# Attention preparation merged into the attention block, with index scores first, rotary queries made per tile, and weights loaded and folded elsewhere

### What is the reference?

```python
def attn(x, W_dkv, W_uk, W_uv, W_dq, W_uq, W_qr, W_kr, W_out, idx_wq, idx_wk, idx_w, raw_delta):
    c_kv = x @ W_dkv                                      # 32 wide
    q_i = (x @ idx_wq).reshape(B_, L_, 4, 64)
    k_i = x @ idx_wk
    s_i = jax.nn.relu(jnp.einsum('bthd,bsd->bths', q_i, k_i))
    I = jnp.einsum('bths,h->bts', s_i, idx_w)
    I = jnp.where(local[None], jnp.inf, I)                # last 64 keys always kept
    I = jnp.where(causal[None], -jnp.inf, I)
    _, idx = jax.lax.top_k(I, 96)
    key_c = (c_kv @ W_uk)[bi, idx].reshape(B_, L_, kk, 8, 64)
    value = (c_kv @ W_uv)[bi, idx].reshape(B_, L_, kk, 8, 64)
    c_q = x @ W_dq                                        # 64 wide
    query_c = (c_q @ W_uq).reshape(B_, L_, 8, 64)
    delta = -2.0 * jnp.pi * jax.nn.sigmoid(raw_delta)
    angles_q = jnp.arange(L_)[:, None] * theta[None, :] + delta
    query_r = _pope((c_q @ W_qr).reshape(B_, L_, 8, 32), angles_q)   # softplus, then rotation
    key_r = _pope((x @ W_kr)[bi, idx], angles_k)
    scores = (q_c . k_c + q_r . k_r) * 96 ** -0.5
    out = softmax(scores) @ v
    return out.transpose(0, 2, 1, 3).reshape(B_, L_, 512) @ W_out

def ffn(h, router_w, shared_gate_w, shared_up_w, shared_down_w, gate, up, down):   # 64 experts, top 8
    top_scores, top_idx = jax.lax.top_k(jax.nn.sigmoid(h @ router_w), 8)
    top_w = top_scores / (jnp.sum(top_scores, axis=-1, keepdims=True) + 1e-09)
    shared = (silu(h @ shared_gate_w) * (h @ shared_up_w)) @ shared_down_w
    routed = sum over all experts of (silu(h @ gate[e]) * (h @ up[e]) * mask[e]) @ down[e]
    return shared + routed

x = x + 0.5 * ffn(layernorm(x)); x = x + attn(layernorm(x)); x = x + 0.5 * ffn(layernorm(x))
```

### Which lines change?

The preparation block is gone. A `Setup` object loads the small attention weights behind the expert loads of the first FFN, takes the sigmoid and the sines of the rotation angle there, and loads the four up and output weights at the start of the attention block. The scale of keys and values is now taken from a bound, the column norms of the key weights, instead of from the largest value. One attention block normalises the tokens, makes the index keys, folds the weights between the transposes and the index keys, and enters the pipeline. The key projection, its softplus and the half-precision table come after the index scores of the first tile, the rotation tables and rotated keys are made by POOL, and the rotated keys are turned just before the first tile's attention. Rotary queries are no longer stored: per tile, one matmul of 512 columns (before, 256) makes both query parts, and ACT and POOL make the softplus, one tile earlier than the queries were made before. Exp and Ln now use one table set, loaded by name. In both FFNs half of the normalised tiles are written by DVE instead of ACT, the sigmoids of the router run chunk by chunk, and the last router logits go ahead of the first gate and up products. The temporary tiles lie in parts of `hot` that the pipeline uses later.

```diff
+def ln_subtract(dve, x, xn, moments, g, normed):
+    for t in range(4 * g + 2, 4 * g + 4):
+        last = dve.tensor_scalar(xn[:, t, :], x[:, t, :], moments[:, t, 0:1], moments[:, t, 4:5],
+                                 ALU.subtract, ALU.mult)
+    last.then_inc(normed, 1)
 def ln_scale(act, x, xn, moments, g, scaled, normed):
     act.wait_ge(scaled, g + 1)
-    for t in range(4 * g, 4 * g + 4):
+    for t in range(4 * g, 4 * g + 2):
         last = act.activation(xn[:, t, :], x[:, t, :], ACT.Identity, scale=moments[:, t, 4:5], bias=moments[:, t, 2:3])
     last.then_inc(normed, 1)
...
+            if setup is not None:
+                setup.first_loads(sp)
...
+                setup.loads(sp)
...
+            def affinity(c):
+                act_e.wait_ge(logits_out, c + 1)
+                act_e.activation(aff[:, 4 * c:4 * c + 4, :], lg[:, 4 * c:4 * c + 4, :], ACT.Sigmoid).then_inc(
+                    affinity_ready, 1)
             for c in range(NC):
                 ln_root(act_e, moments, varied, rooted, c)
                 ln_scale(act_e, x, xn, moments, c, scaled, normed)
-                if c >= 1:
+                if 1 <= c < 3:
                     transposed(c - 1)
-                if c >= 2:
-                    logits_copied(c - 2)
-            transposed(NC - 1)
-            logits_copied(NC - 2)
-            logits_copied(NC - 1)
-            for c in range(NC):
-                act_e.wait_ge(logits_out, c + 1)
-                act_e.activation(aff[:, 4 * c:4 * c + 4, :], lg[:, 4 * c:4 * c + 4, :], ACT.Sigmoid).then_inc(
-                    affinity_ready, 1)
+            logits_copied(0)
+            transposed(2)
+            logits_copied(1)
+            affinity(0)
+            affinity(1)
+            transposed(3)
+            logits_copied(2)
+            affinity(2)
+            logits_copied(3)
+            affinity(3)
+            if setup is not None:
+                setup.angle(act_e)
...
+                setup.sines(act_e)
...
                 logits(c - 1)
+            logits(NC - 1)
             pe.wait_ge(split_done, 2)
-            pe.wait_ge(xT_split, 1)
-            up_step(0, 0, 0, 0)
-            logits(NC - 1)
-            for c in range(1, NC):
+            for c in range(NC):
                 pe.wait_ge(xT_split, c + 1)
                 up_step(0, c, c, c)
...
-    a_tasks, v_tasks, c_tasks = [], [], []
+    a_tasks = [("xT", c) for c in range(NC)] + [("kiT", c) for c in range(NC)]
+    v_tasks, c_tasks = [], []
...
+            if i == -1 and p == 4:
+                a_tasks += [("keyT", c) for c in range(NC)]
+            if p == 4 and 0 <= nn < NT:
+                a_tasks.append(("cq", nn))
             if p == 4 and m < NT:
                 a_tasks.append(("qi", m))
-            if p == 4 and 0 <= n < NT:
-                a_tasks.append(("qabs", n))
+            if p == 4 and 0 <= nn < NT:
+                a_tasks.append(("qabs", nn))
             if p == 4 and m < NT:
                 a_tasks += [("score", m, s, h) for s in range(len(halves(m))) for h in range(IDX_HEADS)]
+            if i == -4 and p == 4:
+                a_tasks += [("kn", h) for h in range(2)]
...
+            setup.brief_loads(sp)
             for i in range(-4, NT):
                 n = i + 1
+                if i == -2:
+                    sp.wait_ge(pads, 1)
+                    for b in range(B):
+                        sp.dma_start(cpad[b, 0:64, :], key3[0:64, b, 32:64]).then_inc(cstored, 16)
+                    sp.wait_ge(a_emptied, A_AT[("kn", 1)] + 1)
+                    for b in range(B):
+                        sp.dma_start(cpad[b, 64:64 + L, :].rearrange("(n p) c -> p n c", p=128),
+                                     val[:, TILES * b:TILES * (b + 1), 0:C]).then_inc(cstored, 16)
+                if i == -1:
+                    sp.wait_ge(cstored, 64)
...
             def queries(n, k):
                 if k == 0:
-                    pool.wait_ge(muq_loaded[n % 2], 16 * (n // 2 + 1))
-                    if n >= 1:
-                        pool.wait_ge(a_emptied, A_AT[("QT", n - 1, 1)] + 1)
-                dst = QN[:, :, 32 + 32 * k:64 + 32 * k]
-                rotate(dst, muq[n % 2], TILES * k + place(n)[1], HEADS).then_inc(q_rotated, 1)
+                    pool.wait_ge(qsoft_step, 3 * n + 3)
+                    pool.tensor_tensor(muq[n % 2][:, :, :], muq[n % 2][:, :, :], qsoft[:, :, :],
+                                       ALU.add).then_inc(muq_ready, 1)
+                    pool.wait_ge(muq_ready, n + 1)
+                    if n >= 2:
+                        pool.wait_ge(a_emptied, A_AT[("QT", n - 2, 1)] + 1)
+                dst = QN[n % 2][:, :, 32 + 32 * k:64 + 32 * k]
+                rotate(dst, muq[n % 2], qtrig, TILES * k + place(n)[1], HEADS).then_inc(q_rotated, 1)
                 pool.wait_ge(q_rotated, 2 * n + k + 1)
...
+            def keys():
+                pool.wait_ge(val_ready, 1)
+                pool.tensor_copy(key3[:, :, 0:C], val[:, :, 0:C])
+                for b in range(B):
+                    n = slice(TILES * b, TILES * (b + 1))
+                    co, si = trig[:, 0:TILES, 0, :], trig[:, 0:TILES, 1, :]
+                    m1, m2 = val[:, n, C:C + Q4], val[:, n, C + Q4:]
+                    for out, m, a in ((0, m1, co), (1, m2, si), (2, m1, si), (3, m2, co)):
+                        last = pool.tensor_tensor(turn[out], m, a, ALU.mult)
+                    link(last)
+                    pool.tensor_tensor(key3[:, n, 64:80], turn[0], turn[1], ALU.subtract)
+                    link(pool.tensor_tensor(key3[:, n, 80:96], turn[2], turn[3], ALU.add))
+                pool.sem_inc(key_ready, 1)
+            pool.memset(key3[:, :, 32:64], 0.0).then_inc(pads, 1)
+            pool.memset(keyT[:, :, 0:64], 0.0).then_inc(pads, 1)
+            setup.rotations(pool)
+            keys()
...
+            def key_parts(h):
+                key = ("kn", h)
+                ps = ring(key)[:, :].rearrange("p (n c) -> p n c", c=64)
+                eight = slice(8 * h, 8 * h + 8)
+                act.wait_ge(a_filled, A_AT[key] + 1)
+                act.activation(val[:, eight, 0:C], ps[:, :, 0:C], ACT.Copy, scale=scale[:, 0:1])
+                act.activation(above[:, eight, :], ps[:, :, C:], ACT.Relu, scale=scale[:, 0:1])
+                act.activation(soft[:, eight, :], ps[:, :, C:], ACT.Abs).then_inc(a_emptied, 1)
+            def query_parts(nn):
+                key = ("qabs", nn)
+                ps = ring(key)[:, :].rearrange("p (a h c) -> p a h c", a=2, c=C)
+                act.wait_ge(a_filled, A_AT[key] + 1)
+                if nn >= 1:
+                    act.wait_ge(muq_ready, nn)
+                if nn >= 2:
+                    act.wait_ge(q_rotated, 2 * (nn - 1))
+                act.activation(qsoft[:, :, :], ps[:, 1, :, :], ACT.Abs).then_inc(qsoft_step, 1)
+                act.activation(muq[nn % 2][:, :, :], ps[:, 1, :, :], ACT.Relu)
+                act.activation(QN[nn % 2][:, :, 0:C], ps[:, 0, :, :], ACT.Copy).then_inc(a_emptied, 1)
+            def query_soft(nn):
+                act.wait_ge(qsoft_step, 3 * nn + 1)
+                act.activation(qsoft[:, :, :], qsoft[:, :, :], ACT.Exp, scale=-1.0).then_inc(qsoft_step, 1)
+                act.wait_ge(qsoft_step, 3 * nn + 2)
+                act.activation(qsoft[:, :, :], qsoft[:, :, :], ACT.Ln, bias=1.0).then_inc(qsoft_step, 1)
+            setup.bound_root(act)
+            for g in range(NT // 4):
+                ln_root(act, moments, varied, rooted, g)
+                ln_scale(act, x, xn, moments, g, scaled, normed)
+                if g >= 1:
+                    empty(("xT", g - 1), xnT[:, (g - 1) * 512:g * 512], ring(("xT", g - 1))[:, :])
+            act.preload_act_table_set("natural_log_exp_and_others")
+            empty(("xT", 3), xnT[:, 3 * 512:], ring(("xT", 3))[:, :])
+            setup.turned_out(act, RV)
+            for c in range(NC):
+                empty(("kiT", c), kiT[:, c * 512:(c + 1) * 512], ring(("kiT", c))[:, :])
+            setup.folded_out(act, RV)
...
+            def key_values():
+                dve.wait_ge(kn_soft, 1)
+                dve.scalar_tensor_tensor(val[:, :, C:], soft, scale[:, 0:1], above, ALU.mult, ALU.add).then_inc(val_ready, 1)
+                dve.wait_ge(val_ready, 1)
+                link(dve.tensor_copy(ctab[:, :, 0, :], val))
+                dve.tensor_tensor(ctab[:, :, 1, :], val, ctab[:, :, 0, :], ALU.subtract).then_inc(ctab_ready, 1)
+            setup.bound(dve, RV[0])
+            for g in range(NT // 4):
+                ln_statistics(dve, link, x, stats, moments, g, varied)
+                if g >= 1:
+                    ln_finish(dve, link, moments, g - 1, rooted, scaled)
+                    ln_subtract(dve, x, xn, moments, g - 1, normed_too)
+            ln_finish(dve, link, moments, NT // 4 - 1, rooted, scaled)
+            ln_subtract(dve, x, xn, moments, NT // 4 - 1, normed_too)
```

(170 more changed lines are left out.)

432 lines of the change are left out of this document (88 added, 344 removed).

### Where does the old version spend its time?

How to read it: one execution, slowest core, us unless ns; L and a number is a source line. 1 busy time by engine, 2 the same in 40 slices (tenths; PEclk the granted TensorE clock), 3 DMA queues, 4 the chain that set the end, 5 groups by cost and what they waited for, 6 DMA issues and landing times. The chain is left out here.

```text
span 1252.1 us, 26884 instructions
## 1 busy us (share of the span) xinstructions
PE 1121.9 (90%) x8663; PEld 905.8 (72%) x8663; DVE 1025.3 (82%) x2048; ACT 700.7 (56%) x1749; POOL 528.7 (42%) x914
## 2 busy tenths in 40 slices
PE   4899999999765879899899998989867999999998
PEld 4788888888543558677777786878655788888886
DVE  5699999999558797887888989874235799999998
ACT  5555555555573555655565665565656555555554
POOL 3233233332003475655667767477534232333231
PEclk9899999999865679999999999999986999999999
DMA  2466777675122110111111111011000677777674
GB/s 54 95 144 143 154 153 149 140 154 114 44 76 83 35 42 14 37 42 43 43 35 42 43 42 43 9 43 42 8 12 7 137 154 150 142 151 156 147 141 100
DMA packets 91897, 105.30 MB, mean 84 GB/s; under 512 B 58080, under 2 KB 75680, under 8 KB 83872
## 3 DMA queue, kind: packets, MB, share of 16 engines
q1 hardware_dynamic: 90752, 103.61, 37.1%
q10 hardware_dynamic: 1056, 0.52, 0.2%
HBM read 99.49 MB, written 4.60 MB: 83 GB/s over the span
## 5 line engine op out<-in xcount | busy, mean ns | idle before, releaser
L332 ACT ACTIVATE silu_f<-bank 128x512 f32<-128x512 f32 x264 | 158.1, 600 | 247.1 <-PE bank L500 247.0
L498 PE MATMUL bank<-xhi_f,whi_f 128*128 128x512 f32 x528 | 211.4, 400 | 12.7 <-ACT silu_f L332 7.3
L231 POOL CAST whi_f<-raw_f 128x256 fp32r<-128x256 f32 (+1 forms) x132 | 61.8, 468 | 377.6 <-issue 264.1
L500 PE MATMUL bank<-xhi_f,wlo_f 128*128 128x512 f32 x528 | 210.9, 399 | 0.0
L499 PE MATMUL bank<-xlo_f,whi_f 128*128 128x512 f32 x528 | 209.6, 397 | 0.0
L439 DVE TENSOR_TENSOR alo_f<-act_f,ahi_f 128x512 fp32r<-128x512 f32 x264 | 203.2, 770 | 0.4
L434 DVE TENSOR_TENSOR act_f<-gated_f,mask_f 128x512 f32<-128x512 f32 x256 | 187.2, 731 | 17.6 <-DVE gated_f L422 5.9
L422 DVE TENSOR_TENSOR gated_f<-silu_f,bank 128x512 f32<-128x512 f32 x256 | 173.5, 678 | 12.8 <-PE bank L500 12.2
L341 ACT ACTIVATE ahi_f<-act_f 128x512 fp32r<-128x512 f32 x264 | 165.1, 625 | 9.2 <-DVE act_f L419 5.1
L1032 DVE TENSOR_SCALAR hot<-idxb,keyno 128x1024 f16<-128x1024 f16 x256 | 148.6, 624 | 0.0
L1164 PE MATMUL bank<-ctab,hot 128*128 128x128 f16 x2048 | 127.4, 221 | 9.4 <-DVE G L1074 6.4
(11 more groups left out here) (200 smaller groups left out, 2023.9 us busy)
## 6 DMA issues: line engine op xcount, KB each, us to landing
mask_f<-mask_dram_f SPq DMA_DIRECT2D x124, 512.0 KB, 6.0
idxb<-idx_dram SPq DMA_DIRECT2D x60, 256.0 KB, 3.7
raw_f<-n_ffn_expert_gate_k_dram SPq DMA_DIRECT2D x64, 64.0 KB, 5.9
raw_f<-in_ffn_expert_up_k_dram SPq DMA_DIRECT2D x64, 64.0 KB, 5.6
raw_f<-n_ffn_expert_down_k_dram SPq DMA_DIRECT2D x64, 64.0 KB, 5.2
muq_dram<-qsp SPq DMA_DIRECT2D x4, 512.0 KB, 3.5
muq<-muq_dram SPq DMA_DIRECT2D x16, 128.0 KB, 2.2
cwin<-cpad SPq DMA_DIRECT2D x80, 16.0 KB, 1.8
```

Source lines behind the costliest of these rows:

```text
L332: act_e.activation(silu[m % 2][:, :], gate_ps[m % 2][:, :], ACT.Silu).then_inc(silu_done, 1)
L498: pe.matmul(out, whi[slot][:, i, :], hi, start=first, stop=False)
L500: return pe.matmul(out, wlo[slot][:, i, :], hi, start=False, stop=last)
```

### What were the times without the change?

| | |
|---|---|
| median of 3 runs | 1257.12 us (1252.13 to 1258.33) |
| profiled execution, its own time | 1254.13 us |
| span of the profile | 1252.1 us |
| PE / PEld busy | 1121.9 us (90%) / 905.8 us (72%) |
| DVE / ACT / POOL busy | 1025.3 us (82%) / 700.7 us (56%) / 528.7 us (42%) |
| PE busy, tenths in 40 slices | `4899999999765879899899998989867999999998` |
| granted PE clock, tenths | `9899999999865679999999999999986999999999` |
| DMA queue q1 | 90752 packets, 103.61 MB |

### What happened to the run time?

About level: a run takes 0.43% less time than it did.

The changed kernel takes 1249.86 us (median of 13 runs, 1245.83 to 1252.71), the kernel before 1256.48 us beside it (1252.13 to 1259.42). The ratio is 0.9957, with a 95% interval from 0.9943 to 0.9971: a real gain, but of 6.6 us where 24 us were forecast. The profiled execution has a span of 1250.2 us against 1252.1 us before, only 1.9 us less: the one of before lies near the fast end of its runs, and the one of the changed kernel (1251.94 us) near the slow end of its own.

A forecast was written before the change was run, and what follows sets the result against it. It took the attention as bound by its chain between engines at the start and mostly TensorE in the loop. Terms -32 + 7 + 8 - 6 + 2 = -21 us, taken as -24 us, gave 1233 us, range 1216 to 1249 us.

The forecast's parts named there:

- some of the filling work hidden: Whole kernel: the reason given for expecting -24 us where the terms sum to -21 us.
- The first index query comes 32 us earlier: Attention start: first index query about 20 us after the first statistics, where 51.8 us passed before; -32 us.
- The moved work gives back 7 us while the pipeline fills: Pipeline filling: key projection and turning of rotated keys now lie there, some of it fitting into waits; +7 us.
- Half a microsecond per tile, 8 us: Between tiles: extra ScalarE operations and a wider query product, against queries ready a tile earlier; +0.5 us for 16 tiles.
- strongest way to end slower: Longer tile hand-over +27 us, POOL's tables +8 us, repeated table loads +6 us: about 1266 us; slower by over 0.5%: 0.04.
- The wider query product: Each tile: a query product of twice the columns, counted within the +8 us for the tiles.
- The FFNs give 3 us each: FFN starts: TensorE's 3.66 us wait for the first silu shrinks as logits and sigmoids come earlier; -6 us for both.
- The sines cost 2 us of table loads: Expert loop's start: the sines need two or three ScalarE table loads; +2 us.

### Why the direction was right and the size wrong

The change gained 6.6 us at the median where 24 us were forecast, and the measured time lies above the range of 1216 to 1249 us. The main cause is the softplus of the rotary queries, which was moved out of the preparation into every tile. It made the 15 intervals between tile outputs 24.2 us longer (490.9 to 515.1 us). With its operations left out they came back to 490.4 us, and the kernel took 1228.7 us, 21.2 us less. The start of the attention became 14.2 us shorter, which is less than the loop lost. So the net gain is that of the starts of the two FFNs: put alone on the kernel before, they gave 1243.2 us, a ratio of 0.9889, where the whole change has 0.9957.

That the kernel became faster at all was in part luck. The forecast allowed 6 us for the FFNs and they gave 12.0 us; with the forecast's own 6 us the gain would be about nothing. The step from its sum of -21 us to -24 us, "some of the filling work hidden", had no number behind it, and its +7 us for the filling had already allowed for that; the filling cost 11.3 us.

- **"The first index query comes 32 us earlier": 26.5 us measured.** The right mechanism, a term too large by a fifth. From the first statistics to the first index query (315.88 to 341.25 us) the path took 25.4 us and not 20 us. The transposed tokens were complete 14.4 us after the first statistics and not 12.8 us. The turning of the weights, which I had left out, took 2.6 us, of which 1.3 us came behind the tokens. The index keys took 5.25 us, not 3.70 us: TensorE, busy 3.8 of 13.1 us during the normalisation, was granted 0.61 of its clock there, and 0.70 in the index keys. The foldings took 4.4 us and not my 3 us. Of the 26.5 us, 1.0 us went to the work ahead of the first statistics, which leaves the 25.5 us of the stage.

- **"The moved work gives back 7 us while the pipeline fills": 9.7 us to the first scores, and 1.6 us to the first output.** The key projection stood between the first two index queries, with little to hide it: they are 9.6 us apart, and were 2.8 us apart. Twenty-nine of its products took 6.39 us, where 32 had taken 4.20 us, at a granted clock of 0.50 (1.2 GHz) against 0.87. TensorE had been granted 1.00 up to 341.2 us, busy 4.4 of the last 4.4 us, and then waited in turns for ScalarE's copies between small products, busy 2.1 of the next 2.7 us at 0.57. By the Trainium skill, "TensorE: Matmul & The Clock Gate", Part 1, the clock has two levels, half and full, chosen by how busy the engine has been; this trace shows both, 0.50 and 1.00. That these waits made the clock fall is likely and not shown by a run.

- **"Half a microsecond per tile, 8 us": 24.2 us, 1.6 us per tile. This is the step that failed.** The forecast named three or four ScalarE operations of 0.38 us and the wider product per tile, 1.5 us for four operations alone, set against it that the queries are ready a tile earlier, and counted half a microsecond. No number stood behind that discount, and POOL's addition of the two parts was not in it. ScalarE is 56% and POOL 42% busy over the kernel, but both are on the path just there. Exp and Ln (0.41 and 0.42 us) stood ahead of the query copies that the next scores wait for: put behind them, with no work left out, the kernel took 1241.2 us, and TensorE's wait for these copies fell from 10.3 to 2.0 us. The addition on POOL (0.77 us) stood between two softmax divisions that follow each other without a pause: without it the kernel took 1242.3 us, and TensorE's wait for the divided rows fell from 19.2 to 14.0 us. Abs and Relu stood ahead of the first index scores: without them it took 1246.8 us, only 3.0 us less than the changed kernel. Taken away one by one the three shorten the 15 intervals by 9.0, 10.0 and 6.6 us, and the median time by 8.7, 7.6 and 3.0 us; the last is the least certain. The forecast's strongest way to end slower had the ScalarE part of this mechanism at +27 us, without POOL's addition, and held it for unlikely.

- **The wider query product**, part of those 8 us, cost nothing. Cutting it from 512 to 256 columns, with the softplus already out, left the 15 intervals at 491.0 us against 490.4 us. With 256 columns TensorE's work on it was 5.5 us less over twelve intervals, and its wait for ScalarE just behind it 5.4 us longer (8.2 us against 2.8 us). Busy time on TensorE, at 90% the fullest engine, was no price at a place where it waits. With the softplus in, this was not tried.

- **"The FFNs give 3 us each": 5.8 and 6.2 us.** The wait for the first silu was seen, but not what hangs on it. Before, TensorE's clock fell to the low level behind the waits of 3.66 and 1.97 us; between 28 and 47 us it was granted 0.82. After, between 28 and 42 us, it was granted 1.00. The rest comes from the shorter normalisation and the earlier sigmoids, which were not taken apart.

- **"The sines cost 2 us of table loads": nothing.** The trace has no table load of ScalarE at the two Sin operations, which took 0.21 and 0.30 us at 57 us. In the kernel before, Sin came behind a Sigmoid and there was a load of 1.28 us between them, at 347.4 us. The first FFN ends at 314.6 us with the sines and loads in it, and at 314.9 us without them.

- **One table set for Exp and Ln.** The Trainium skill, "ScalarE: Activation LUTs", Table sets, says that one set holds both, so that one load serves them. The trace agrees: there is one load of 1.28 us for both, at 328.4 us, and none in the tiles, while the kernel before loaded at Exp and again at Ln, for the keys (338.2 and 340.1 us) and for the queries (349.8 and 361.2 us).

From the trace of the kernel before, the failed step could have been seen. TensorE's first transpose of P waited on POOL 11.7 us in the loop. One of these waits, 1.84 us up to 601.35 us, was for a division that POOL began at 600.41 us without idle time ahead of it. Ahead of about half of the divisions POOL was idle and waited for VectorE (24 of the 47 recorded in twelve intervals), and yet others came late: an engine with no idle time ahead of what another engine waits for is full at that place, whatever its share of the whole.

What stays open: how the +9.7 us of the pipeline's filling divide between the low clock and the order of the tasks, since no run moved the key projection; and how much Abs and Relu cost by themselves.

### What carries over to other kernels?

Work moved from a preparation into a pipelined loop is priced by what stands behind it in its engine's order, not by the engine's busy share: look for the copies, scores or divisions that another engine waits for, and put the moved work behind them. Here moving the same Exp and Ln from ahead of the copies to behind them brought back 9.0 us. When a change has parts that do not depend on each other, price them apart: the small one, in the FFN starts, held more than the whole gain.

### What did the hardware show that was not expected?

Twice as many columns in one product per tile had no effect on the loop, 490.4 us against 491.0 us, although the two instructions that make the product took a mean of 682 ns instead of 452 ns each. Sin after Silu needed no new table in ScalarE, while Sin after Sigmoid did. And the same 128 x 64 products of the key projection ran at about 0.13 us each in one place (4.20 us for 32) and 0.22 us in another (6.39 us for 29), with a granted clock of 0.87 against 0.50: nearly the ratio of the clocks, 1.7.
